# The high part of each GELU tile made by ScalarE instead of VectorE

**Profiler page.** The page is one execution under the profiler, slowest core; times in us unless marked ns, Lnnn a source line. Parts: engine busy times, 40 slices in busy tenths (PEclk is TensorE's granted clock), DMA queues, the critical chain, the costliest instruction groups (busy, mean ns, idle before and its releaser), DMA issues. The chain is left out here.

```text
span 3191.3 us, 41319 instructions
## 1 busy us (share of the span) xinstructions
PE 2921.6 (92%) x15424; PEld 1893.1 (59%) x15424; DVE 1881.5 (59%) x2979; ACT 1275.5 (40%) x2341; POOL 1411.3 (44%) x628
## 2 busy tenths in 40 slices
PE   4999996998999994999999999959999999999947
PEld 3788884554555443787778877724444444444435
DVE  6566564665666545655555554367777777777433
ACT  1121220655555552322222222116666666666611
POOL 4131321655656560101111111047867867866655
PEclk8999996998999996999999999969999999999979
DMA  6656565554444405533343232244234242332069
GB/s 202 214 191 233 175 211 130 126 123 104 121 108 108 108 26 155 154 94 107 112 120 97 90 115 89 69 126 112 59 76 98 57 114 57 86 75 58 17 209 287
DMA packets 248957, 384.11 MB, mean 120 GB/s; under 512 B 20689, under 2 KB 125138, under 8 KB 248786
## 3 DMA queue, kind: packets, MB, share of 16 engines
q1 hardware_dynamic: 223170, 310.97, 35.4%
q0 software_dynamic: 15168, 53.50, 5.4%
q10 hardware_dynamic: 10448, 17.32, 1.6%
HBM read 254.32 MB, written 126.88 MB: 119 GB/s over the span
## 5 line engine op out<-in xcount | busy, mean ns | idle before, releaser
L838 ACT ACTIVATE att_probs<-att_t_bank 128x512 f32<-128x512 f32 (+3 forms) x1792 | 858.3, 558 | 598.3 <-PE att_t_bank L945 586.7
L793 POOL TENSOR_TENSOR att_probs<-att_probs 128x2048 f32<-128x2048 f32 (+1 forms) x224 | 885.1, 3952 | 404.2 <-PE att_acc L963 402.3
L869 DVE TENSOR_REDUCE att_row_max<-att_s_bank 128x1 f32<-128x512 f32 (+3 forms) x1024 | 644.9, 635 | 389.8 <-PE att_s_bank L924 287.5
L924 PE MATMUL att_s_bank<-att_ks,att_qs 96*128 96x512 f32 (+3 forms) x1792 | 736.6, 422 | 71.2 <-DMA att_ks<-scratch_k1l 33.3
L945 PE MATMUL att_t_bank<-att_qs,att_ks 97*128 97x512 f32 (+3 forms) x1792 | 700.9, 403 | 19.9 <-DMA att_qs<-att_neg_max 14.6
L924 PEld LDWEIGHTS att_s_bank<-att_ks,att_qs 96*128 96x128 f32 x1792 | 349.7, 197 | 444.8 <-issue 151.5
L869 DVE TENSOR_REDUCE att_unit_max<-att_s_bank 128x1 f32<-128x512 f32 (+3 forms) x768 | 472.6, 615 | 85.9 <-PE att_s_bank L924 42.9
L963 PE MATMUL att_acc<-att_probs,att_vs 128*32 128x512 f32 (+3 forms) x3584 | 428.4, 571 | 0.0
L945 PEld LDWEIGHTS att_t_bank<-att_qs,att_ks 97*128 97x128 f32 x1792 | 347.6, 196 | 76.2 <-ACT att_probs L838 23.5
L1268 POOL TENSOR_TENSOR ffn_y_lo<-ffn_h,ffn_y_hi 128x1024 fp32r<-128x1024 f32 x16 | 39.3, 2455 | 653.6 <-ACT ffn_y_hi L1316 653.6
L1347 ACT ACTIVATE ffn_gelu<-ffn_hid,ffn_b 128x512 f32<-128x512 f32 x128 | 88.3, 690 | 482.8 <-PE ffn_hid L1543 482.8
(11 more groups left out here) (154 smaller groups left out, 3865.1 us busy)
## 6 DMA issues: line engine op xcount, KB each, us to landing
ffn_w_lo<-scratch_w_low SPq DMA_DIRECT2D x112, 256.0 KB, 2.7
scratch_v<-proj_full SPq DMA_DIRECT2D x64, 256.0 KB
att_qs<-scratch_q0h SPq DMA_DIRECT2D x64, 256.0 KB, 7.0
att_ks<-scratch_k0h SPq DMA_DIRECT2D x32, 512.0 KB, 9.6
att_vs<-scratch_v SPq DMA_DIRECT2D x32, 512.0 KB, 4.8
scratch_att<-att_att_sb ACTq DMA_DIRECT2D x64, 256.0 KB, 3.6
att_qs<-scratch_q1h SPq DMA_DIRECT2D x64, 256.0 KB, 7.9
att_ks<-scratch_k1h SPq DMA_DIRECT2D x32, 512.0 KB, 10.0
```

Source lines behind the costliest of these rows:

```text
L793: nc.gpsimd.tensor_tensor(to, to, probs[:, (g + 1) % PROBS, :, 0:w2], ALU.add).then_inc(added, 1)
L838: nc.scalar.activation(probs[:, g % PROBS, h, 0:w], t_bank[:, u % TBANKS, 0:w], ACT.Exp, scale=SCALE).then_inc(exps, 1)
L869: nc.vector.tensor_reduce(to[:, half % 2, h * HT + t:h * HT + t + 1], s_bank[:, i % SBANKS, 0:w], AX.X, ALU.max).then_inc(s_free, 1)
L924: last = nc.tensor.matmul(to[:, 0:w], qs[0:ROWS, n % RING, hf, h, t * P:(t + 1) * P], ks[0:ROWS, n % RING, h, k0:k0 + w], start=True, stop ...
```

**Old kernel.**

| what | number |
|---|---|
| time, median of 3 runs | 3203.38 us |
| profiled execution, its own time / span | 3193.01 / 3191.3 us |
| feed-forward stage on TensorE | about 1252 to 2057 us of the span |
| 1500 to 1600 us: PE, DVE, ACT, POOL busy | 97.40, 55.12, 25.38, 15.45 us |
| 1500 to 1600 us: granted clock | 1.00 |
| matmul ends, inside a chunk | one every 0.227 us (12 start from 1661.28 to 1663.77) |
| GELU (L1347, ACT) | 128 instructions, median 690 ns |
| high part (L1486, DVE cast) | 128 instructions, min/median/max 415/427/1458 ns |
| low part (L1488, DVE) | 128 instructions, min/median/max 691/693/1672 ns |
| `shifted` (L1412, DVE) | 4 of 407 ns mean for a piece |
| `y_high` (L1316, ACT) | 1061 ns mean |
| `low_parts` (L1268, POOL) | 2403 ns mean |
| function table loads of ScalarE in the stage | 14 at L1309 (square root), 14 at L1347 (GELU) |

**Reference program.**

```python
def _L0_xattn_ref(q, k, ...):
    ...                                   # attention of 16 heads, causal
    att_h = att_h + q
    att_h = _layer_norm(att_h, ln_g, ln_b)
    ff = jax.nn.gelu(att_h @ W1.T + b1, approximate=False) @ W2.T + b2   # W1: 2048 x 512, W2: 512 x 2048
    return ff + att_h
```

**Patch.** For each tile, ScalarE waits for its own GELU and, from the third tile on, for TensorE's release of the place in `g_hi`; then it copies the tile with rounding into `g_hi`, ahead of its other work of that tile. VectorE's copy and its two waits are gone; it waits for the high part and subtracts as before.

```diff
@@ block.scalar, for each chunk n and tile f
                     nc.scalar.activation(gelu[:, f % 2, :], hid[:, f % 2, :], ACT.Gelu, bias=b1[:, f:f + 1]
                                          ).then_inc(gelu_ready[f % 2], 1)
+                    act.wait_ge(gelu_ready[f % 2], n * (FT // 2) + f // 2 + 1)
+                    if n or f > 1:
+                        act.wait_ge(g_used[f % 2], n * (FT // 2) + f // 2)
+                    nc.scalar.activation(g_hi[:, f % 2, :], gelu[:, f % 2, :], ACT.Copy).then_inc(g_hi_ready, 1)
                     if n == 0 and f + AHEAD < SPLITS:
                         high_weights(f + AHEAD)
@@ block.vector
             for n in range(NCHUNK):
                 for f in range(FT):
                     s = f % 2
-                    dve.wait_ge(gelu_ready[s], n * (FT // 2) + f // 2 + 1)
-                    if n or f > 1:
-                        dve.wait_ge(g_used[s], n * (FT // 2) + f // 2)
-                    nc.vector.tensor_copy(g_hi[:, s, :], gelu[:, s, :]).then_inc(g_hi_ready, 1)
                     dve.wait_ge(g_hi_ready, n * FT + f + 1)
                     nc.vector.tensor_tensor(g_lo[:, s, :], gelu[:, s, :], g_hi[:, s, :].bitcast(FP32), ALU.subtract
                                             ).then_inc(g_ready[s], 1)
```

**Predicted.** The prediction took TensorE to bound the feed-forward stage, idle 18.4 us of some 805 us at seven chunk borders. It summed 3203.4 - 6 (chunk starts) + 1.4 (chunk ends) = 3199 us, range 3190 to 3208.

**Outcome.** The kernel needs nearly the same time, 0.4% less.

The changed kernel took 3188.52 us (median of 19 runs, 3177.36 to 3203.36); the kernel before took 3203.38 us (median of 19, 3188.84 to 3211.32). The ratio is 0.996, with a 95% interval of 0.9946 to 0.9975: 8 to 17 us less.

What follows compares the result with a forecast made beforehand.

Steps and rivals of the forecast that it cites:

- within 0.5%: Whole kernel: measured time stays within 0.5% of the kernel before; chance 0.92, against 0.05 for faster and 0.03 for slower.
- inside a chunk the move is hidden: Feed-forward, inside a chunk: a GELU tile is wanted only 5.4 us after its hidden tile, so moving the high part hides entirely.
- a ScalarE copy of this shape takes 0.62 us and needs no table load: Feed-forward, ScalarE: each high-part copy takes 0.62 us, 79 us busy off the path; table loads stay 14 at each place.
- The way to a slower end: Chunk borders: ScalarE's copy queues with residual copies or slows under GpSimd's load, losing some 0.8 us per border: 3209 us.
- the chain at a chunk's end: Chunk's end, 6.9 us against 5.4 us of products: copy at 0.62 for 0.43 adds about 0.2 us, 1.4 us for seven.
- the saving at a chunk's start: Chunk's start: low part begins near 1653.1 instead of 1653.99, keeps 1.65 us; about 0.85 us saved per border, 6 in all.
- the net of the stage: Feed-forward stage: 6 us saved at chunk starts, less 1.4 us lost at chunk ends.

**Why the prediction was right in direction and short in size.**

The prediction was 3199 us, with a range of 3190 to 3208 and 92% on "within 0.5%". The measured median of 3188.52 us lies 1.5 us below the range; the ratio of 0.996 is within half a per cent, the case held likeliest, with an interval that reaches just past it.

**The main cause.** TensorE bounds the feed-forward stage, and what the change could win there lay at one place in each of seven chunks, ahead of the chunk's first output product: its matmuls waited about 1.3 us there, 8.9 us in all, and with the slower start behind the wait the loss was 10.6 us. At that place GpSimd finishes the last chunk's residual while VectorE makes the high and low part of the chunk's first GELU tile, and VectorE's two instructions took 1.46 and 1.65 us there instead of 0.43 and 0.69. With the high part on ScalarE, which took its 0.63 us also there, the low part was done 0.12 us before the product started; the matmuls' waits went from 8.9 to 0 us and those of their weight loads from 11.6 to 1.6 us, and the time from the stage's first output product to its last went from 802.1 to 793.7 us. With the high part moved for these seven tiles alone it was 792.3 us, with it moved for the 121 others alone 803.6 us. With nothing moved, but GpSimd made to wait for those two VectorE instructions, it was 791.5 us: they fell back to 0.43 and 0.69 us and the waits were gone. So VectorE was slow there because GpSimd ran beside it. Of the 10.6 us the change leaves 0.8 at the weight loads and pays 1.4 at the chunks' ends; 8.4 us are left.

**Point by point.**

- That inside a chunk the move is hidden held: with the 121 tiles moved that don't start a chunk, TensorE had no wait there, only those at the borders between chunks.
- That a ScalarE copy of this shape takes 0.62 us and needs no table load held: 0.63 us, and the stage still has 14 table loads at each of its two places. The way to a slower end, that the copy queues at the border or runs longer beside GpSimd, did not come: at the border near 1650 us it starts 0.03 us behind its GELU, and all 128 take 631 to 634 ns.
- That the chain at a chunk's end (GELU, high, low, layer-norm shifts, y_high, low_parts) gets 0.2 us longer per border, 1.4 us in all, held to the tenth: 9.5 us of waits became 10.9. With the high part on ScalarE only at a chunk's start they stayed 9.5.
- The step that failed is the saving at a chunk's start: "If it keeps its 1.65 us, about 0.85 us is saved at each border, 6 us in all", where "it" is VectorE's low part. The low part did not keep 1.65 us; it took 1.01 to 1.05 us. At the border near 1650 us, where it took 1.01, the chain from the GELU's end to the low part's end fell from 3.18 to 1.71 us (1652.46 to 1655.64 before, 1651.29 to 1653.00 after). That is 1.47 us, more than the matmuls' wait of 1.28 us and nearly the 1.51 us that the wait cost with the slow start behind it (10.6 us over seven borders). From a chunk's first hidden product to its first output product it took 7.02 us before and 5.61 us after, so the term of 6 us measured 9.9 us (seven times 1.41 us), and the net of the stage 4.6 us forecast and 8.4 us measured.

**Why 1.65 us was no duration.** In the profile the slow instructions are a wait for GpSimd plus their own time. At the same border before the change, GpSimd's last residual instruction ended at 1653.67 (1648.63 + 5.04) and the cast at 1653.96, 0.29 us later; GpSimd's next one ended at 1655.09 and the low part at 1655.64, 0.55 us later. After the change the residual ended at 1652.45 and the low part at 1653.00, again 0.55 us later. The other six borders of each kernel give the same: 0.28 or 0.29 us for the cast, 0.54 to 0.56 us for the low part. Each VectorE instruction thus ends its own time (0.43 and 0.69) less about 0.14 us after the GpSimd instruction during which it came up. The low part now comes up 0.46 us before the end of the residual's last instruction (1651.99 to 1652.45) instead of behind the start of a new one of 1.48 us; 1652.45 - 0.14 - 1651.99 = 0.32 us of standing, and 0.69 of work, make the 1.01 measured. This could have been worked out before: the copy would end near 1653.1 while the residual ran to 1653.67, so the low part would end near 1653.67 + 0.55 = 1654.2 instead of 1655.64, 1.4 us earlier. That is ahead of the 1654.46 (1655.74 - 1.28) from which the matmuls waited, and a little behind the 1654.03 (1655.71 - 1.68) from which the weight load did. GpSimd's next instruction took 1.60 us in the change and 1.48 before.

The Trainium skill, page "SBUF — State Buffer", section "Who interferes with whom", says that a VectorE instruction in a two-port mode, which a cast can take, or a VectorE instruction with two inputs in SBUF, contends with a GpSimd instruction that reads SBUF, that the later one blocks until the first is through, and that ScalarE never waits on anyone. The traces agree on what they can show: 1.46 for 0.43 us, 1.65 for 0.69 us, both ending a fixed time behind GpSimd's instruction, and 631 to 634 ns for all 128 copies on ScalarE. In which mode the cast ran, no trace here shows. In the Trainium skill, page "Perfetto Trace Analysis", section "Optimizing Scalar/DVE Operations", it is said that an operation either engine can do is faster on VectorE where a performance mode is at hand, and that moving some of it may make sense where VectorE is saturated. With the first half the times agree (0.43 against 0.63 us), though no trace names the mode. Saturation was not what made the move pay here: VectorE was busy 55% of the time inside the stage (55.12 us of 1500 to 1600), and the move paid at the 7 tiles of 128 that met GpSimd.

**What stays open.** The comparison of medians gave 14.9 us and the ratio some 12.8 us (0.4% of 3203), the time from the first output product to the last only 8.4. The rest of the span took 2389.2 and 2396.7 us in two profiles of the unchanged kernel, so their scatter can hold the rest, and the ratio's interval reaches down to 8 us. In a later comparison 23 runs of the kernel before had a mean span of 3197.3 us at a mean granted clock of 0.949, and the 19 runs of the change 3187.9 us at the same clock: 9.4 us. That is nearer to the 8.4 us, but these are runs of different occasions, and it isn't shown that nothing lies outside.

**What to carry to other kernels.**

When an instruction takes 1.65 us in a few places and 0.69 us in the others, the 1.65 isn't a duration to be kept in a sum: look for what it stands behind, and work out where in that other instruction it will come up after the change. Look for such places by the maximum in the min/median/max of a group, since the median of 128 tiles hides the seven that count. Then ask of each whether anyone waits for it: the low part of a chunk's second tile took as long (1.66 us), and that cost nothing. And once VectorE against GpSimd is the cause, holding GpSimd back by one wait until TensorE's next operand is done is as good a cure as moving the work to a third engine. Here the hold alone shortened the stage by 10.6 us and the move of all tiles by 8.4 us, since the move also lengthened the chain at a chunk's end; both together gave 9.3 us, no sum of the two.

**What the runs showed of the hardware that was not expected.**

VectorE's instructions ended a fixed time behind GpSimd's: the cast 0.28 or 0.29 us, the subtraction 0.54 to 0.56 us, at the borders of both kernels, that is about 0.14 us less than each takes alone. Such an instruction is recorded as busy for the time that it stands, so the profile shows no wait of VectorE, and TensorE's wait behind it had "issue" as its releaser, with no engine named.

The runs of one kernel differ by some 25 us, and a longer run goes with a lower mean granted clock: of the 12 runs with the high part on ScalarE at the chunks' starts alone, one had a span of 3175.1 us at 0.951 and one of 3198.5 us at 0.945. The feed-forward stage, with a granted clock of 1.00, repeated within 0.2 us in two profiles each of the kernel before and of the change. So a change of 8 us in it is plain from one profile of each kernel, where nineteen runs of the whole gave only 8 to 17 us.
